# Head attention of a hybrid block: one score pair's TensorE work regrouped, output projection transposed in float32r

### What is the reference?

```python
def _L0_attn_a_ref(x, W_K, W_Q, W_V, W_O):        # 16 heads of 64
    k = jnp.einsum('ahe,bce->bach', W_K, x)
    q = jnp.einsum('ahe,bce->bach', W_Q, x)
    v = jnp.einsum('ahe,bce->bach', W_V, x)
    scores = jnp.einsum('bach,baCh->bacC', k, q)
    mask = jnp.tril(jnp.ones((seq, seq), dtype=scores.dtype))
    masked = jnp.tril(scores) - 10000000000.0 * (1.0 - mask)
    attn = jax.nn.softmax(masked / np.sqrt(d_head), axis=-1)
    z = jnp.einsum('bach,bacC->baCh', v, attn)
    z_flat = z.transpose(0, 2, 1, 3).reshape(b, seq, -1)
    return jnp.einsum('ef,bcf->bce', W_O, z_flat)
...
    x = x + _L0_attn_a_ref(_layernorm(x, axis=-1), ...)
    x = x + _L0_ffn_ref(_layernorm(x, axis=-1), ...)
    x = x + _L0_attn_b_ref(_layernorm(x, axis=-1), ...)
    x = x + _L0_ffn_ref(_layernorm(x, axis=-1), ...)
```

### What does the change do?

The weights of the output projection get a low part as well. The projection is computed transposed, `outT = W_O z`, as three float32r products with 512 columns in place of four fp32 products with 128 columns; z is evacuated as a high and a low part. Once per batch row the sum is evacuated to `outT`, which lies in the idle `z_sb`, and four fp32 transposes bring it back into the bank of Q, from which it is added to `x`. On TensorE an even half is now scores, V, Q, output projection, K; an odd half is scores and the value products of both halves of the pair before. V is produced one pair at a time in the even halves. The orders of ScalarE and VectorE follow.

```diff
-        WOT_sb = sb("WOT_sb", [P, HA // 2, D], at=head_weights)
+        WOT_hi, WOT_lo = (sb("WOT_" + part, [P, HA // 2, D], f32r, at=head_weights) for part in ("hi", "lo"))
...
-                    for dst, scale in ((WQT_hi, DHA ** -0.5), (WKT_hi, 1.0), (WVT_hi, 1.0), (WOT_sb, 1.0)):
+                    for dst, scale in ((WQT_hi, DHA ** -0.5), (WKT_hi, 1.0), (WVT_hi, 1.0), (WOT_hi, 1.0)):
...
-                    for lo, hi, scale in ((WQT_lo, WQT_hi, DHA ** -0.5), (WKT_lo, WKT_hi, 1.0), (WVT_lo, WVT_hi, 1.0)):
+                    for lo, hi, scale in ((WQT_lo, WQT_hi, DHA ** -0.5), (WKT_lo, WKT_hi, 1.0), (WVT_lo, WVT_hi, 1.0),
+                                          (WOT_lo, WOT_hi, 1.0)):
...
-            zT = sb("zT", [P, 2, T], at=st)
+            zT_hi, zT_lo = sb("zT_hi", [P, 2, T], f32r, at=st), sb("zT_lo", [P, 2, T], f32r, at=st)
+            outT = z_sb[:, 2 * HB:2 * HB + NT, :].rearrange("p t e -> p (t e)")
...
+            TURN_AT = 3
...
                     def out_of(b, g):
                         pe.wait_ge(zT_ready, START + b * PAIRS + g + 1)
                         if g == 0:
-                            pe.wait_ge(x_done, START + b)
+                            pe.wait_ge(outT_ready, START + b)
+                        for left, right in ((WOT_hi, zT_hi), (WOT_hi, zT_lo), (WOT_lo, zT_hi)):
+                            mm = nc.tensor.matmul(bankO[:, :], left[:, g, :], right[:, g % 2, :],
+                                                  start=(g == 0 and left is WOT_hi and right is zT_hi),
+                                                  stop=(g == PAIRS - 1 and left is WOT_lo))
+                        if g == PAIRS - 1:
+                            mm.then_inc(outT_done, 1)
+                    def turn_back(b):
+
+                        pe.wait_ge(outT_ready, START + b + 1)
                         for i in range(NT):
-                            mm = nc.tensor.matmul(bankO[:, i * D:(i + 1) * D], zT[:, g % 2, i * P:(i + 1) * P],
-                                                  WOT_sb[:, g, :], start=(g == 0 and i == 0), stop=(g == PAIRS - 1),
-                                                  skip_group_check=True)
-                        if g == PAIRS - 1:
-                            mm.then_inc(row_done, 1)
+                            mm = nc.tensor.transpose(bankQ[:, i * D:(i + 1) * D], outT[:, i * P:(i + 1) * P],
+                                                     ident[:, :])
+                        mm.then_inc(row_done, 1)
+
+                    def V_of(g):
+
+                        return (g + 1) // 2, (g + 1) % 2
 
                     def row(b, u):
                         first, last = is_row(b, 0), is_row(b, B - 1)
                         for n in range(HALVES):
                             g = n // 2
                             scores(b, n)
-                            ahead_too = g < PAIRS - 1 or not last
-                            if n % 2 == 0 and ahead_too:
+                            if n % 2 == 0:
+                                if g == PAIRS - 1 and last:
+                                    out_of(b, g - 2)
+                                    continue
+                                quarter, part = V_of(g)
+                                project_V(u if quarter < NT else 1 - u, quarter % NT, part)
...
+                                if n == TURN_AT + 1 and not first:
+                                    pe.wait_ge(x_done, START + b)
...
-                                if g < PAIRS - 1:
-                                    project_Q(b, u, g + 1)
-                                    project_K(b, u, g + 1)
-                                else:
-                                    project_Q(b + 1, 1 - u, 0)
-                                    project_K(b + 1, 1 - u, 0)
-                            if n % 2 == 1:
-                                if ahead_too:
-
-                                    pe.wait_ge(q_ready, START + b * PAIRS + g + 2)
-                                if n == AHEAD_TR and not last:
-                                    ahead.pe_transpose(pe, b + 1, 1 - u)
-                                if n == ROUTE_TR and not first:
-                                    route.norm.pe_transpose(pe, b - 1, 1 - u)
-                                if n == ROUTE_LOGITS and not first:
-                                    route.pe_logits(pe, b - 1, 1 - u)
-                                if n == ROUTE_RANK and not first:
-                                    route.pe_rank(pe, b - 1, 1 - u)
-                                quarter = g // 2 + 1
-                                if quarter < NT or not last:
-                                    pe.wait_ge(k_ready, START + b * PAIRS + g + (2 if ahead_too else 1))
-                                    project_V(u if quarter < NT else 1 - u, quarter % NT, g % 2)
-                            if n >= 2:
+                                here = (b, u, g + 1) if g < PAIRS - 1 else (b + 1, 1 - u, 0)
+                                project_Q(*here)
+                                if g >= 2:
+                                    out_of(b, g - 2)
+                                elif not first:
+                                    out_of(b - 1, PAIRS + g - 2)
+                                project_K(*here)
+                                continue
+                            if g >= 1:
+                                PV(b, n - 3)
                                 PV(b, n - 2)
                             elif not first:
-                                PV(b - 1, HALVES + n - 2)
-                            if n % 2 == 0 and n >= 4:
-                                out_of(b, n // 2 - 2)
-                            elif n % 2 == 0 and not first:
-                                out_of(b - 1, PAIRS + n // 2 - 2)
+                                PV(b - 1, HALVES - 2)
+                                PV(b - 1, HALVES - 1)
+                            if n == TURN_AT and not first:
+                                pe.wait_ge(q_ready, START + b * PAIRS + g + 2)
+                                turn_back(b - 1)
+                            if n == AHEAD_TR and not last:
+                                pe.wait_ge(q_ready, START + b * PAIRS + g + 2)
+                                ahead.pe_transpose(pe, b + 1, 1 - u)
+                            if n == ROUTE_TR and not first:
+                                pe.wait_ge(q_ready, START + b * PAIRS + g + 2)
+                                route.norm.pe_transpose(pe, b - 1, 1 - u)
+                            if n == ROUTE_LOGITS and not first:
+                                pe.wait_ge(q_ready, START + b * PAIRS + g + 2)
+                                route.pe_logits(pe, b - 1, 1 - u)
+                            if n == ROUTE_RANK and not first:
+                                pe.wait_ge(q_ready, START + b * PAIRS + g + (1 if last else 2))
+                                route.pe_rank(pe, b - 1, 1 - u)
 
                     ahead.pe_transpose(pe, 0, 0)
                     pe.wait_ge(xnT_ready, START + 1)
                     pe.wait_ge(ahead.lo_ready, START + 1)
-                    for part in range(2):
-                        if part == 0:
-                            project_Q(0, 0, 0)
-                            matmul3(bankK[:, :], WKT_hi[:, 0, :], WKT_lo[:, 0, :], ahead.hi[:, 0, :],
-                                    ahead.lo[:, 0, :]).then_inc(k_done, 1)
-                            pe.wait_ge(k_ready, START + 1)
-                        else:
-                            pe.wait_ge(v_ready, START + 1)
-                        project_V(0, 0, part)
+                    project_V(0, 0, 0)
+                    project_Q(0, 0, 0)
+                    project_K(0, 0, 0)
                     each_row(pe, row)
                     PV(B - 1, HALVES - 2)
+                    PV(B - 1, HALVES - 1)
                     out_of(B - 1, PAIRS - 2)
-                    PV(B - 1, HALVES - 1)
                     out_of(B - 1, PAIRS - 1)
+                    turn_back(B - 1)
...
                     def evac_z(b, g):
                         act.wait_ge(z_done, START + b * PAIRS + g + 1)
-                        nc.scalar.activation(zT[:, g % 2, :], bankZ[:, :], ACT.Copy).then_inc(zT_ready, 1)
+                        nc.scalar.activation(zT_hi[:, g % 2, :], bankZ[:, :], ACT.Copy).then_inc(zT_hi_ready, 1)
+
+                    def evac_out(b):
+                        act.wait_ge(outT_done, START + b + 1)
+                        nc.scalar.activation(outT[:, :], bankO[:, :], ACT.Copy).then_inc(outT_ready, 1)
 
...
-                                if n % 2 == 0 and ahead_too and k < 2:
-                                    evac = (evac_Q, evac_K)[k]
+                                if n % 2 == 0 and ahead_too and k == 0:
+                                    quarter, part = (g + 1) // 2, (g + 1) % 2
+                                    if quarter < NT:
```

(68 more changed lines are left out.)

### What did one profiled run look like?

One profiled execution on the slowest core, in us unless ns is written; L12 is line 12 of the kernel. 1 busy time (PEld: TensorE's weight loads), 2 busy tenths in 40 slices (PEclk: granted clock), 3 DMA queues, 4 the chain that ended last, 5 costly groups with the idle time before them and its releaser, 6 DMA issues. The chain is left out here.

```text
span 1516.2 us, 29954 instructions
## 1 busy us (share of the span) xinstructions
PE 1284.3 (85%) x8079; PEld 952.3 (63%) x8079; DVE 912.2 (60%) x3717; ACT 786.8 (52%) x2347; POOL 550.1 (36%) x831
## 2 busy tenths in 40 slices
PE   2899999999999997579992799999996877299990
PEld 1566666766666665468881577777773445188870
DVE  1567677776777765334432588878874777333444
ACT  1577777777777775234440355555552334144430
POOL 1112142323333233324442233333323588644440
PEclk9999999999999999789995799999998999599995
DMA  9000000000000000112221000000000001222226
GB/s 290 12 1 1 2 14 5 14 8 11 9 8 9 8 12 17 45 47 63 64 64 52 14 15 15 17 13 0 1 2 0 15 28 34 69 61 64 63 60 170
DMA packets 66713, 53.02 MB, mean 35 GB/s; under 512 B 7309, under 2 KB 59450, under 8 KB 66586
## 3 DMA queue, kind: packets, MB, share of 16 engines
q1 hardware_dynamic: 50784, 30.45, 7.5%
q0 software_dynamic: 8896, 17.84, 3.6%
q10 hardware_dynamic: 6906, 3.26, 0.8%
HBM read 29.48 MB, written 22.05 MB: 34 GB/s over the span
## 5 line engine op out<-in xcount | busy, mean ns | idle before, releaser
L1268 ACT ACTIVATE prob<-prob,negmax 128x512 f32<-128x512 f32 (+3 forms) x512 | 282.7, 554 | 123.0 <-DVE negmax L1350 122.9
L1350 DVE CUSTOM_DVE_ANT_0 prob<-bank,mask 128x512 f32<-128x512 f32 (+3 forms) x512 | 227.2, 480 | 109.2 <-PE bank L1125 108.6
L1410 POOL TENSOR_TENSOR Vs<-Vh_sb,rinv 128x256 f32<-128x256 f32 x128 | 78.2, 611 | 386.9 <-DVE rinv L1327 386.9
L1017 POOL DMA_INDIRECT expert_out<-f_x_yb,f_x_to x142 | 136.4, 961 | 193.3 <-DVE f_x_yb L1003 157.0
L1138 PE MATMUL bank<-prob,Vs 128*64 128x512 f32 (+3 forms) x1024 | 166.8, 447 | 2.8 <-ACT zT L1257 2.8
L661 POOL DMA_INDIRECT expert_in<-f_xn,f_slot x128 | 126.9, 991 | 43.1 <-issue 31.2
L941 PE MATMUL bank<-f_x_xbT,W_sb 128*128 128x256 f32 x568 | 138.1, 387 | 1.3 <-DVE f_x_xbT L977 1.3
L1138 PEld LDWEIGHTS bank<-prob,Vs 128*64 128x64 f32 x1024 | 62.3, 136 | 94.3 <-issue 82.4
L963 ACT ACTIVATE f_x_hid<-bank,cols 128x256 f32<-128x256 f32 x144 | 63.8, 474 | 105.3 <-PE bank L941 105.3
L1001 DVE CAST f_x_to<-f_x_this_to 128x1 int32<-128x1 f32 x142 | 21.8, 154 | 156.6 <-DMA expert_out<-f_x_yb,f_x_to 88.4
L941 PEld LDWEIGHTS bank<-f_x_xbT,W_sb 128*128 128x128 f32 x568 | 104.7, 194 | 13.8 <-DVE f_x_xbT L977 2.1
(11 more groups left out here) (263 smaller groups left out, 3181.6 us busy)
## 6 DMA issues: line engine op xcount, KB each, us to landing
f_x_xb<-expert_in SPq DMA_DIRECT2D x73, 130.0 KB
b_crows<-expert_out SPq DMA_DIRECT2D x16, 256.0 KB, 3.1
c_crows<-expert_out SPq DMA_DIRECT2D x16, 256.0 KB, 5.0
expert_out<-f_x_yb,f_x_to POOLq DMA_INDIRECT x142
x_sb<-in_L_attn_a_x_dram SPq DMA_DIRECT2D x8, 256.0 KB, 6.5
W_sb<-in_L_ffn_W_dram SPq DMA_DIRECT2D x1, 2048.0 KB, 10.2
expert_in<-f_xn,f_slot POOLq DMA_INDIRECT x128, 2.3
out_dram<-x_sb ACTq DMA_DIRECT2D x8, 256.0 KB, 4.2
```

The costliest lines, as they stand in the source:

```text
L1017: pool.indirect_dma_start(yg, bass.IndirectOffsetOnAxis(ap=self.to[:, t:t + 1], axis=0), self.yb[:, t, :], None).then_inc(self.stored[t], 16)
L1268: nc.scalar.activation(mine, mine, ACT.Exp, scale=-1.0, bias=negmax[:, n % 4, t, a:a + 1], accum_out=rowsum[:, n % 4, t, a:a + 1]).then_in ...
L1350: nc.vector.tensor_tensor_reduce(out=prob[:, n % 4, a, columns_of(n, which)], in0=bankS[which][a][:, 0:width[i]], in1=mask[:, T - width[i] ...
L1410: nc.gpsimd.tensor_tensor(Vs[:, m % 4, :, :].rearrange("p t (a d) -> p t a d", a=2), V_sb[:, quarter % 2, small:big + 1:big - small, pair] ...
```

### How long did it take before?

| what | value |
|---|---|
| median of the runs | 1523.43 us |
| the profiled execution, its own time | 1517.95 us |
| its span in the trace | 1516.2 us |
| busy over the span: TensorE, VectorE, ScalarE | 1284.3, 912.2, 786.8 us |
| all value products (one line, x1024) | 166.8 us busy |
| output projection (one line, x512) | 75.0 us busy |
| one fp32 transpose of 128x128, 12 of them in the stretch 230 to 430 us | 2.0 us busy together |
| one low part, VectorE subtracting 128x512 from PSUM | 0.69 us |

### What did the forecast say?

TensorE was taken to bound the head-attention stage: 1523.4 - 44 (its work) + 8 (transposes) + 2 (ends) + 10 (waits) = about 1499 us. Predicted 1498 us, between 1483 and 1516, faster with 0.87.

### Did it help?

Change in run time: +0.62%.

| | before | after |
|---|---|---|
| median, 20 runs each | 1522.83 us | 1534.43 us |
| range | 1515.95 to 1531.55 us | 1524.1 to 1538.62 us |
| ratio, 95% interval | | 1.0062 (1.0042 to 1.0082) |
| span of the profiled execution | 1516.2 us | 1536.0 us |
| TensorE, VectorE, ScalarE busy | 1284.3, 912.2, 786.8 us | 1278.2, 950.9, 792.4 us |

A forecast was written before the change was run, and what follows sets the result against it.

The forecast's parts named there:

- the term for waits: Head-attention stage: VectorE and ScalarE near 90% and strictly in order make TensorE wait sometimes, 0.15 us a pair, 10 us.
- TensorE's own work: Head-attention stage: cheaper projection and fewer form changes save 0.69 us a pair, 44 us over 64 pairs, all on the path.
- The route to a slower kernel: Low part of z blocks masking on VectorE; score banks free late, pair 8.5 us, about 1540 us; slower given 0.07.
- the 10 us for transposes and ends: Added in the sum: 8 us for four fp32 transposes per batch row and 2 us at both ends of the stage.
- The split: Per pair on TensorE: 0.39 us saved by the float32r projection, 0.3 us by four form changes instead of seven.
- The transposes back: Four fp32 transposes per batch row on TensorE, at most 1.09 us a row, adding 6 to 9 us.
- The 2 us for both ends: Start and end of the head-attention stage: low weights and the longer last chain add 2 us.
- The granted clock: Head-attention stage: TensorE taken to be busy throughout at full granted clock; no loss from the clock in the sum.

### Why was the prediction wrong?

**The main cause of the measured outcome.** The new order puts K last in the even half, and so the subtraction that makes its low part last on VectorE. It waits for ScalarE's copy of K (42.9 us in a stretch of 400 us, 23.3 us before). Behind it in VectorE's order stand the side work of other batch rows (adding, normalising, routing) and the masks of the odd half, which free the score banks that TensorE needs next. With that one instruction moved behind two masks of the odd half, and nothing else changed, the kernel took 1501.98 us in place of 1534.43 us, and the stage, from its first to its last wide score group, 519.8 us in place of 547.1 us. So the change held about 22 us of gain and lost about 32 us to the place of one instruction.

**The step that failed** was the term for waits: 0.15 us a pair, 10 us in all, "above all where the routing steps fall on VectorE". The place was right and the size was not. By TensorE's own work the 63 pairs should have become about 42 us shorter (63 times 0.73 us, less seven times 0.58 us for the transposes back, both measured below). They became 11.2 us longer, 547.1 us against 535.9 us, so waits and the lower clock that came with them took about 53 us, by this estimate, where 10 us were put. Moving the low part of K took 27.3 us of that away; about 26 us were left. That this kernel comes near the forecast of 1498 us does not make the sum right.

The term was sized from how full the engines would be, near 90%. In the changed kernel VectorE had 75.37 us of a 100 us stretch, and even with the low part of K moved 80.02 us, and busy time says nothing of order. In the pair looked at, the first mask starts 3.34 us behind the odd scores, against 1.56 us before and 1.77 us with the instruction moved. That delay could have been laid out from the order in the diff: K's last product, ScalarE's copy, VectorE's subtraction, the side work, the mask.

**The route to a slower kernel** was given as the low part of z blocking the masks, with 1540 us. The side and nearly the time were right, the instruction was not, so the nearness of the time is luck. (The pair of 8.5 us that it names, with the 10 us for transposes and ends, adds up to about 1546 us, not 1540.) Without any low part of z, in the new order, the kernel still took 1530.23 us; with K's moved it took 1507.1 us without and 1501.98 us with the low part of z. TensorE's products waited for the low part of z in the changed kernel too, but only 3.6 us in 400 us.

**TensorE's own work** was forecast to fall by 0.69 us a pair, to 7.6 us, "all on the path". The size held where no side work is on VectorE: such quiet pairs of the first batch row take 7.57 us against 8.30, a fall of 0.73. On the path it was only there; in later rows nearly every pair of the changed kernel is longer than 8.2 us. The split was off. The new order with the plain fp32 projection brings a quiet pair from 8.30 to 7.75 us, 0.55 us where 0.3 was given, and the float32r projection a further 0.18 us there. The projection alone, in the old order, brings it to 8.10 us, 0.20 us where 0.39 was given, and that kernel took 1528.75 us. In the old order the projection in float32r is still entered from and left for another form, so it takes 0.90 us, and only between Q and K in the new order 0.69 us. The page "TensorEngine Tiling (Array Packing)" of the Trainium skill, section "Key Properties", says that a change of the tiling mode, unlike a change of the tile, drains TensorE. By that rule fewer changes are worth time by themselves, and the traces agree: the first product behind a change takes 0.34 us to the next start where 0.23 us is usual. It is not the tiling mode alone, though: with the fp32 projection between Q and K, all of them 128x128, the first float32r product behind it still takes 0.32 us (91.85 to 92.17 us in that trace).

**The transposes back** were put at 6 to 9 us. With K's low part moved, the pair that holds them takes 8.15 us against 7.57, 0.58 us a row; that is 5 us over eight rows, so this term was slightly high and harmless. The 2 us for both ends are not borne out at the start: the first wide scores come at 46.9 us against 49.85 us before, 3.0 us sooner.

**The granted clock** was taken as 1.00 in the stage, as it was before. In the changed kernel it was 0.96 in the stretch 330 to 430 us, with dips such as 0.83 in 350 to 360 us behind a wait of 1.41 us for VectorE. With the low part of K moved it was 1.00 in that stretch, with more products in it, so these dips came with TensorE's waits and not with the form of the products. The deepest dip did not go: it is 0.72 in 320 to 330 us of the changed kernel and 0.66 in 310 to 320 us with the low part of K moved, each time behind two waits where the row loop jumps back. What the dips cost cannot be separated from the waits by these runs.

**What stays open.** The trace shows nothing that TensorE waits for where the row loop jumps back; the kernel before has one such wait, of 1.84 us, the changed one two, of 1.89 and 0.94 us. About 26 us of waits are left with the low part of K moved, and no run divides them. ScalarE starts its copy of K in the pair looked at 0.49 us behind the odd scores, after an exponential; whether an earlier copy would do as well was not tried. Nor is it settled why the float32r projection in the old order, with quiet pairs 0.20 us shorter, came out 0.3% slower. Of the 11.6 us between the medians, 8.2 us is what the traces put up to the end of the stage; what lies behind it is later stages with the same work at slightly different clocks (0.91 and 0.89), which vary from one execution to the next.

### What carries over to other kernels?

When work on the bottleneck engine is reordered, write down for each helper engine what now stands behind the instruction whose input comes last: a wait there delays everything queued behind it, and average busy shares do not show it. A pair without side work can run at the forecast rate (7.57 us here) while nearly all the others do not, so read the rate where every kind of side work is present. If a good reorder measures slower, first move the instruction that gained the wait; here that turned +0.6% into -1.4%. The same edit in the old order cost 7%, as the products of V there wait for the low part of K: TensorE waited 54.8 us for it in 400 us.

### What did the runs show of the hardware?

Between changes of form, a group of products costs more than the sum of its starts: three float32r products of 512 columns took 0.69 us between others of the same form, and 0.90 us between value products and scores. TensorE's granted clock fell behind short idle times. In the changed kernel, windows of 10 us:

```profile
310.00:320.00 10.00, 8.85 (x67) 5.52 (x65) 8.78 (x47) 6.84 (x21) 1.23 (x2) 1.00 0.01 2
320.00:330.00 10.00, 7.17 (x40) 5.46 (x36) 4.91 (x25) 5.43 (x17) 2.23 (x3) 0.72 0.02 5
...
350.00:360.00 10.00, 8.47 (x51) 5.59 (x49) 6.09 (x24) 7.09 (x21) 4.49 (x11) 0.83 0.00 0
```

and TensorE's waits in the last two of them (timeline of TensorE):

```profile
323.00 0.50 PE L1129 MATMUL bank<-Q_hi,K_hi 64*128 64x512 f32 x2 [1.89 <-issue]
...
325.88 0.37 PE L440 MATMUL bank<-WVO_hi,a_xnT_hi 128*128 128x256 f32 x1 [0.94 <-issue]
...
354.79 0.47 PE L440 MATMUL bank<-a_xnT_hi,A_hi 128*128 128x512 f32 x1 [1.41 <-DVE a_xnT_lo L435]
```

"issue" means that the trace shows nothing that TensorE waited for. The mean clock of 0.72 says that part of that window ran at the lower level of 1.2 GHz. In the section "A second HAM failure mode: psum-queue depth-cycling" the page "TensorE: Matmul & The Clock Gate" of the Trainium skill tells of a kernel whose frequent short idle times between groups of products made the clock swing between its two levels; this trace agrees, by the rows above. The longest wait does not tell by itself whether the clock falls: one of 1.41 us stands ahead of the 0.83, while the kernel before waited 1.84 us once in 320 to 330 us, and its clock there was 1.00. With the low part of K moved, the two waits at the jump of the row loop are 1.99 and 0.93 us, and the window that holds them is

```profile
310.00:320.00 10.00, 9.07 (x49) 6.82 (x51) 5.56 (x25) 4.68 (x14) 1.71 (x3) 0.66 0.04 12
```
